# Holding back table loads at the start of an embedding look-up and MLP kernel

### What is the reference?

```python
e = jnp.stack([tbl_0[ids[:, 0]], ..., tbl_26[ids[:, 26]]], axis=1)      # 512 x 27 x 128
interactions = jnp.einsum('bfd,bgd->bfg', e, e).reshape(B, F * F)
x = interactions[:, TRIL_IDX]                                           # the 351 pairs f > g
z = jnp.concatenate([r_bottom_mlp_out, x], axis=1)
h = jnp.concatenate([z, r_bottom_mlp_out], axis=1)
h = jnp.maximum(h @ W_top1 + b_top1, 0.0)
h = jnp.maximum(h @ W_top2 + b_top2, 0.0)
y = h @ W_top3
```

### Which lines change?

SyncE waits, after issuing the loads of parts 0 and 1, until the first table's ids (loaded on ScalarE's queue) and part 0 have landed, and only then issues the load of part 2 and all that follows. TensorE's dummy products at the start go from 14 to 10.

```diff
@@ -226,6 +226,8 @@
             sp.dma_start(ids[:, :], ids_in).then_inc(ids_loaded, 16)
             load_chunk(0)
             load_chunk(1)
+            sp.wait_ge(hot_ids_loaded[0], 16)
+            sp.wait_ge(raw_loaded[0], 16)
             load_chunk(2)
             load_hot_ids(1)
             sp.dma_start(ident[:, :], ident_in).then_inc(ident_loaded, 16)
@@ -378,7 +380,7 @@
                 last.then_inc(y_summed, 1)
 
             pe.wait_ge(cold_set, 1)
-            warm(14, gram[:, 3 * B:3 * B + P])
+            warm(10, gram[:, 3 * B:3 * B + P])
             look_up(0)
             look_up(1)
             look_up(2)
```

### What does the profiler show before the change?

The page is one execution under the profiler, slowest core; times in us unless marked ns, Lnnn a source line. Parts: engine busy times, 40 slices in busy tenths (PEclk is TensorE's granted clock), DMA queues, the critical chain, the costliest instruction groups (busy, mean ns, idle before and its releaser), DMA issues.

```text
span 112.1 us, 2666 instructions
## 1 busy us (share of the span) xinstructions
PE 104.6 (93%) x1096; PEld 94.1 (84%) x1096; DVE 70.4 (63%) x142; ACT 63.5 (57%) x128; POOL 67.0 (60%) x68
## 2 busy tenths in 40 slices
PE   6997899999999999998999999699999979969992
PEld 6983788888888888998999999598997979959980
DVE  5399999999999999910098046921793142078120
ACT  4259497996997990983096255711784112077111
POOL 0787777777788777877777777777777600000000
PEclk9999999999999999999999999999999999999999
DMA  2998999988769912121221122112211200000000
GB/s 40 345 257 316 335 390 382 331 319 299 214 185 392 392 64 53 50 50 47 64 59 47 53 57 64 48 47 60 63 47 47 61 15 0 6 0 0 0 0 1
DMA packets 5661, 14.57 MB, mean 130 GB/s; under 512 B 1681, under 2 KB 1937, under 8 KB 5522
## 3 DMA queue, kind: packets, MB, share of 16 engines
q1 hardware_dynamic: 3314, 10.06, 25.0%
q0 software_dynamic: 2048, 4.20, 13.5%
q10 hardware_dynamic: 288, 0.15, 0.7%
HBM read 14.41 MB, written 0.00 MB: 129 GB/s over the span
## 4 chain that ended last, share of the span: by engine, by line
POOL 45%; PE 31%; issue 14%; DMA 5%; ACT 2%; DVE 1%
POOL rows L260 45%; PE mlp L358 10%; PE gram L332 7%; PE mlp L369 6%; DMA rows<-in_cold,ids 4%; PE mlp L338 3%; PE turned L269 2%; PE turned L316 2%; DMA ids<-in_ids 2%; PE mlp L377 2%; ACT pairs L210 1%; DVE embed L201 1%; ACT distance L613 0%; ACT h L609 0%
## 5 line engine op out<-in xcount | busy, mean ns | idle before, releaser
L260 POOL DMA_INDIRECT rows<-in_cold,ids x64 | 66.8, 1044 | 21.7 <-issue 19.2
L298 PE MATMUL gram<-onehot,hi 128*128 128x512 f32 (+1 forms) x96 | 35.5, 378 | 1.0 <-ACT onehot L587 1.0
L298 PE MATMUL gram<-onehot,lo 128*128 128x512 f32 (+1 forms) x96 | 34.6, 368 | 0.0
L210 DVE COPY pairs<-gram 30x128 f32<-30x128 f32 (+4 forms) x64 | 18.1, 283 | 21.9 <-PE gram L332 16.4
L466 DVE TENSOR_SCALAR onehot<-hot_ids,consts 128x1024 fp32r<-128x1024 int16 (+1 forms) x45 | 29.9, 720 | 1.9 <-DMA hot_ids<-in_hot_ids 1.9
L210 ACT COPY pairs<-gram 30x128 f32<-30x128 f32 (+4 forms) x64 | 16.5, 258 | 14.8 <-PE gram L332 10.4
L298 PEld LDWEIGHTS gram<-onehot,hi 128*128 128x128 f32 x96 | 18.1, 188 | 5.0 <-ACT onehot L587 1.9
L298 PEld LDWEIGHTS gram<-onehot,lo 128*128 128x128 f32 x96 | 18.1, 189 | 2.8
L550 ACT CAST hi<-raw 128x1024 fp32r<-128x1024 f32 (+2 forms) x12 | 12.5, 1047 | 7.1 <-DMA raw<-in_hot 4.9
L332 PE MATMUL gram<-embed 128*64 128x60 f32 x512 | 15.8, 222 | 0.3 <-ACT embed L566 0.3
L332 PEld LDWEIGHTS gram<-embed 128*64 128x64 f32 x512 | 15.3, 138 | 1.0 <-issue 0.7
(11 more groups left out here) (29 smaller groups left out, 73.9 us busy)
## 6 DMA issues: line engine op xcount, KB each, us to landing
raw<-in_hot SPq DMA_DIRECT2D x6, 512.0 KB, 5.4
raw<-in_hot SPq DMA_DIRECT2D x4, 640.0 KB, 4.6
hot_ids<-in_hot_ids SPq DMA_DIRECT2D x5, 256.0 KB, 6.5
rows<-in_cold,ids POOLq DMA_INDIRECT x64, 3.0
w_pairs<-in_w_pairs SPq DMA_DIRECT2D x1, 1024.0 KB, 7.1
raw<-in_hot SPq DMA_DIRECT2D x2, 256.0 KB, 3.9
w_bot<-in_w_bot SPq DMA_DIRECT2D x1, 512.0 KB, 6.8
w<-in_w SPq DMA_DIRECT2D x1, 512.0 KB, 8.0
```

The costliest lines, as they stand in the source:

```text
L210: last = copy(pairs[lane * QUAD:lane * QUAD + n, t % 2, :, q * QUAD:(q + 1) * QUAD], own[:, q % 2 * S + col:q % 2 * S + col + JB, :])
L260: pool.indirect_dma_start(out=rows[:, t % 2, c, :], out_offset=None, in_=cold_in[c], in_offset=bass.IndirectOffsetOnAxis(ap=ids[:, t * len ...
L298: last = pe.matmul(found[:, f, :], part[:, c % HILO, at:at + D], onehot[:, (KT_AT[h] + kt) % ONE, f, s0:s1], start=(kt == 0 and part is hi ...
```

### How fast was the old version?

| what | value |
|---|---|
| time, median of 3 | 113.76 us (113.14 to 114.66) |
| profiled execution, own time / span | 114.12 us / 112.1 us |
| busy: PE / VectorE / ScalarE / GpSimd | 104.6 / 70.4 / 63.5 / 67.0 us |
| first look-up product starts | 6.60 us |
| first dummy products on PE | 28 records from 1.06 us, 5.71 us |
| DMA rate in the 2nd, 3rd and 6th of 40 slices | 345, 257, 390 GB/s |

### What was expected?

TensorE and GpSimd's gathers, meeting at 72 us, were taken to bound the kernel. A 0.8 us TensorE delay would come out of the 1.0 us wait for rows: 113.76 + 0.1, about 113.9 us, range 113.1 to 114.8 us.

### Faster or slower?

The kernel now needs 1.1% more time.

| | before | after |
|---|---|---|
| time, median of 20 | 113.85 us | 114.62 us (114.19 to 116.43) |
| ratio, with 95% interval | | 1.0107 (1.0080 to 1.0133) |
| profiled execution, own time / span | 114.12 / 112.1 us | 115.99 / 114.2 us |
| ScalarE's cast of part 2 begins | 7.54 us | 8.82 us |
| first look-up product | 6.60 us | 6.66 us |

The changed kernel is slower, by 0.7% to 1.1%: the medians of all 20 differ by 0.77 us, the ratio stands for 1.2 us of 113.8 us. The ratio leaves out each kernel's slowest executions, those over 1.5% above its fastest, seven of the 20 before and six of the 20 after. In eight of the changed kernel's 20 executions, the profiled one among them, TensorE's granted clock fell to half after 13 us for a while; these took 115.5 to 116.4 us. The other twelve have a median of 114.50 us and spans of 112.4 to 112.9 us.

The account below looks back on a forecast made before the run.

Parts of the forecast that it names:

- The mechanism up to 13 us: Part 2 to ScalarE's cast, one-hots, then TensorE: later look-ups move back 0.4 to 1.3 us, likely 0.8 us.
- The waits: On the load queue ahead of part 2: over at an estimated 4.7 us, part 0 having landed at about 5.1 us before.
- the load of 512 KB: Part 2 on the load queue: some 1.94 us plus 1.3 to 1.5 us, landing at 7.9 to 8.2 us, or near 8.8 us.
- the 0.8 us are taken from the 1.0 us wait for rows: At 72 us, TensorE's wait for gathered rows absorbs the delay; the end stays, give or take 0.3 us.
- a second bound: GpSimd's stream of gathers, meeting TensorE's at 72 us, where TensorE had waited 1.0 us for rows.
- The gain at the front: TensorE's first look-ups start perhaps 0.5 us earlier, which only lengthens its wait for ScalarE.
- four dummies fewer: At TensorE's start: first look-ups perhaps 0.5 us earlier with these too, only lengthening the wait for ScalarE.
- the way to a slower kernel: TensorE's slow first pace behind ten dummies, later parts late: 3.5 us lost, 1.0 absorbed, 116.3 us; chance of slower 0.05.

### Why was the prediction wrong?

The forecast was that the end moves by 0.1 us. It moved by 0.8 us (medians of all 20, 113.85 and 114.62 us) to 1.2 us (ratio 1.0107, 1.0080 to 1.0133).

**Main cause.** The load of the third table part (part 2, counted from 0) is on the path that sets the end, and holding it back makes it land 1.3 us later, at 8.80 us instead of 7.5 us. ScalarE casts that part before it makes the last one-hots of the first table, and TensorE waits for those: its look-ups go on at 12.81 us instead of 11.54 us. From there to the end TensorE's waits, none above 1.0 us and all but 0.3 us of them in the kernel before too, are for copies and activations that follow from its own products, so the delay travels with them. With this one load put ahead of the two waits, and all else as changed, the kernel took 1.0015 (0.9981 to 1.0049) of the time before; with the waits alone and the dummies of before it took 1.0068 (1.0029 to 1.0108), with the dummies alone 0.9991 (0.9959 to 1.0023).

**The mechanism up to 13 us: right, its size too small.** The forecast had the chain from load to cast to one-hots to TensorE, with 0.4 to 1.3 us of delay for TensorE's later look-ups and 0.8 us as likely. It was 1.27 us. Two terms were short. The waits were taken to be over at 4.7 us, because less would travel beside the first loads; they were over at 5.04 us, as the first ids landed at 5.02 us, no sooner than before. And the load of 512 KB was taken as 1.94 us, the time of a 32 KB load, plus 1.3 to 1.5 us, 3.2 to 3.4 us in all; it took 3.76 us, and 3.84 and 3.88 us in two further traces of kernels that hold it back.

The Trainium skill's page "DMA: Bandwidth & Descriptors", section "Anatomy of one DMA — SWDGE (gpsimd) path", fits a transfer as about 2.0 us plus its bytes at 436 GB/s, which an estimate makes 3.2 us for this load. That fit is for transfers that GpSimd issues; here SyncE issues, and the measured 3.76 to 3.88 us decides.

**The step that failed: "the 0.8 us are taken from the 1.0 us wait for rows".** The profile before had TensorE wait 1.0 us at 71 us for gathered rows, and its chain of waits ran 45% through GpSimd, so I read the gathers as a second bound that would hide a delay of TensorE of up to 1.0 us. But that gather took 3.94 us to land, where the others near it took 2.4 to 2.9 us. In four other traces some gather between 60 and 73 us also took 3.6 to 4.1 us, but none of these made TensorE wait. Before, over that stretch (gathers, shortest, median and longest landing):

```profile
DMA to landing us min/median/max: 2.4/2.5/3.9
```

With gathers for only two of the four tiles (the other two reuse their rows), so that no such wait can be, the kernel before took 1.0007 (0.9967 to 1.0047) of its time: in the usual execution the gathers hide nothing. The spans say the same: 54 executions of the kernel before, beside later runs, had a median of 111.5 us, where the profiled one had 112.1 us, or 111.1 us without the wait. The twelve executions after at full clock had a median of 112.7 us. That difference, 1.2 us, is TensorE's 1.27 us almost whole. In time it is less sure: those twelve have a median of 114.50 us, 0.65 us above the 113.85 us of the kernel before beside them, which beside later runs took 113.39 to 113.45 us; why it was slower there is open.

The profile had a warning: its own time, 114.12 us, was above the median of 113.76 us. A slack seen in an execution that is slower than the median may be what made it slower.

**The gain at the front: right that it does not pass on, wrong that it exists.** The forecast had the first look-ups 0.5 us earlier. They began at 6.66 us against 6.60 us, because VectorE's first one-hots wait for the first ids and began at 5.12 us against 5.06 us. Over all traces this start scatters, from 4.70 to 5.19 us in four with part 2 and all behind it held back and from 4.50 to 5.72 us in five with nothing held, so no gain from holding the loads shows.

**Fewer dummies, and the clock.** That four dummies fewer would cost nothing was right (0.9991 with the fewer dummies alone). The forecast named the slow pace of TensorE's first products, returning in the gap in front of the first look-ups, as the way to a slower kernel, at 116.3 us. No run shows that. TensorE's clock did fall, in eight of 20 executions that took 115.5 to 116.4 us, but behind another gap: the 1.6 us and 0.8 us in which TensorE waits for ScalarE's two one-hots. With the dummies of before it fell as well, in four of eight.

**What stays a rough split.** TensorE turns its first gathered rows at 28.2 us with the load held back and at 26.8 us with it not held. With the load held but ScalarE's one-hots moved ahead of its cast, this came at 27.3 us, so 0.9 us of the 1.4 us came back, while the ratio was still 1.0064 (1.0040 to 1.0088) and the median span 112.0 us, against 111.5 us of the kernel before. The limit there is the fifth part (part 4), which landed 0.7 us later than before. It may be late because the third part stands ahead of it in the queue, but in the trace with the fewer dummies alone it was nearly as late (cast at 14.26 us against 14.62 us) though the third part was early. Whether holding back the third part costs at a second place is therefore not shown.

### What carries over to other kernels?

Before a wait is counted as slack, see whether it is in the usual execution: compare the profiled execution's own time with the median, and the duration behind the wait with its neighbours. In an ordered load queue a wait delays everything behind it, so ask of the first load behind it when its user needs it; here it landed at 7.5 us with nothing held, some 5.4 us after its issue, and TensorE's path was waiting for it. If a load is held to free bandwidth for another, look first at whether that other one is short of bandwidth at all.

### What did the runs show of the hardware?

**The clock falls behind short gaps, in some executions.** After idle gaps of 1.6 and 0.8 us with two products between them, PEclk was 0.50 in the profile after, and products of 512 columns came every 0.43 us instead of 0.23 us; 1.6 us were lost in all. In the two kernels that hold part 2 back and leave the gaps, this happened in 12 of 28 executions; in all other executions whose clock is known (the kernel before and six variants) in two of 109. One of these two has a trace, and there the gaps were 1.0 and 0.8 us, as part 2 came late by chance. With dummy products in the gaps it happened in none of five; at 12 in 28 that would come about by luck once in some 16 times, so that the dummies prevent it is likely, not shown. The 0.50 is the lower of the two levels, 1.2 of 2.4 GHz. The Trainium skill's page "TensorE: Matmul & The Clock Gate", section "Part 1: The HAM clock gate", calls the lower level the default, which activity lifts; the traces agree, in that the gaps come first and the clock comes back while TensorE is busy. Of the start no row here shows it: the granted clock reads 1.00 from the first dummy product on.

**One load's time varies a good deal.** Issued at the same moment, 2.15 us, the load of part 2 took 5.26, 5.35, 5.52 and 6.12 us in four traces of kernels that do not hold it back, and in a fifth its cast began as early as 6.64 us, so it took under 4.5 us. Since TensorE's path hangs on this load, part of the scatter of the kernel before, 110.7 to 112.8 us of span in 54 executions, can come from there; how much was not measured.
